# Order of score events and transposed scores in an attention step, on a ring of seven PSUM banks

**Profiler page.** One profiled execution on the slowest core, in us unless ns is written; L12 is line 12 of the kernel. 1 busy time (PEld: TensorE's weight loads), 2 busy tenths in 40 slices (PEclk: granted clock), 3 DMA queues, 4 the chain that ended last, 5 costly groups with the idle time before them and its releaser, 6 DMA issues.

```text
span 1436.9 us, 23251 instructions
## 1 busy us (share of the span) xinstructions
PE 1393.1 (97%) x9220; PEld 994.1 (69%) x9220; DVE 806.3 (56%) x1424; ACT 513.5 (36%) x749; POOL 415.3 (29%) x490
## 2 busy tenths in 40 slices
PE   5899999999999999999999999999999999999999
PEld 4677878778888877555455455454687888888887
DVE  5764444552533286589898898895442232443222
ACT  3452221111211110477777767777311121111110
POOL 3441112763111271723322322341221131121111
PEclk9999999999999999799999999999999999999999
DMA  7336986777575685834334346322056667645653
GB/s 267 147 147 263 337 319 244 288 275 238 192 255 212 206 293 181 243 93 112 93 74 112 91 104 145 87 66 91 12 213 229 234 241 245 247 180 189 247 197 126
DMA packets 78155, 270.66 MB, mean 188 GB/s; under 512 B 14624, under 2 KB 26592, under 8 KB 56544
## 3 DMA queue, kind: packets, MB, share of 16 engines
q1 hardware_dynamic: 58272, 225.90, 45.7%
q0 software_dynamic: 9984, 25.44, 6.9%
q10 hardware_dynamic: 9792, 17.83, 3.7%
HBM read 204.11 MB, written 64.49 MB: 187 GB/s over the span
## 4 chain that ended last, share of the span: by engine, by line
PE 86%; DVE 5%; ACT 2%; POOL 2%; issue 2%; ACTq 1%; DMA 1%; POOLq 0%; DVEq 0%
PE fb L1433 41%; PE fb L1503 16%; PE po L1635 10%; PE fb L1591 7%; PE fb L1617 6%; PE fb L1556 3%; DVE max_half L1213 2%; PE fb L1478 1%; ACTq L1348 1%; POOL gs L991 1%; DMA slot<-slots_scratch 1%; PE fb L1576 1%; ACT probs L1373 1%; DVE xn L1116 0%; DVE slot L1127 0%
## 5 line engine op out<-in xcount | busy, mean ns | idle before, releaser
L1433 PE MATMUL fb<-xh,slot 128*128 128x512 f32 (+1 forms) x1664 | 530.6, 393 | 10.2 <-DVE xl L1122 3.2
L1433 PEld LDWEIGHTS fb<-xh,slot 128*128 128x128 f32 (+1 forms) x1664 | 309.7, 186 | 83.7 <-DVE ub L1132 4.6
L1433 PE MATMUL fb<-xl,slot 128*128 128x512 f32 (+1 forms) x832 | 324.6, 390 | 0.0
L1373 ACT ACTIVATE probs<-fb 128x1024 f32<-128x1024 f32 (+1 forms) x276 | 253.0, 940 | 103.0 <-PE fb L1556 62.6
L1213 DVE TENSOR_REDUCE max_half<-fb 128x1 f32<-128x512 f32 (+2 forms) x448 | 261.0, 642 | 34.0 <-PE fb L1591 25.0
L980 POOL TENSOR_TENSOR gs<-gb,gs 128x512 fp32r<-128x512 f32 (+1 forms) x88 | 113.5, 1290 | 531.2 <-ACT gs L1328 531.1
L1503 PE MATMUL fb<-slot,gs 128*128 128x512 f32 (+1 forms) x1020 | 243.8, 394 | 3.4 <-DVE slot L1127 3.4
L1503 PEld LDWEIGHTS fb<-slot,gs 128*128 128x128 f32 (+1 forms) x1020 | 188.5, 188 | 49.0 <-issue 4.4
L1303 ACT ACTIVATE th<-fb 128x512 f32<-128x512 f32 (+1 forms) x88 | 52.5, 596 | 422.6 <-PE fb L1433 417.7
L1433 PEld LDWEIGHTS fb<-xl,slot 128*128 128x128 f32 (+1 forms) x832 | 155.1, 186 | 33.0
L1132 DVE SCALAR_TENSOR_TENSOR ub<-th,fb 128x512 f32<-128x512 f32 (+1 forms) x88 | 60.5, 687 | 205.4 <-ACT th L1303 205.4
(11 more groups left out here) (92 smaller groups left out, 1256.8 us busy)
## 6 DMA issues: line engine op xcount, KB each, us to landing
slot<-slots_scratch SPq DMA_DIRECT2D x141, 1024.0 KB, 5.7
slots_scratch<-slot SPq DMA_DIRECT2D x17, 1024.0 KB, 3.9
slots_scratch<-stage SPq DMA_DIRECT2D x8, 1024.0 KB, 10.4
o_scratch<-osb POOLq DMA_DIRECT2D x32, 256.0 KB, 3.4
ks<-kh_scratch SPq DMA_DIRECT2D x44, 128.0 KB, 6.1
qs<-qh_scratch POOLq DMA_DIRECT2D x88, 64.0 KB, 2.5
v_scratch<-va SPq DMA_DIRECT2D x16, 272.0 KB, 2.1
vq<-v_scratch POOLq DMA_DIRECT2D x16, 272.0 KB, 7.4
```

Source lines behind the costliest of these rows:

```text
L1373: nc.scalar.activation(pr[g % 2][:, 2 * pair:2 * pair + 2, 0:width], banks[:, a:a + 2, 0:width], ACT.Exp, scale=SCALE).then_inc(ex_ok, 1)
L1433: last = nc.tensor.matmul(bank, w, x, start=i == 0, stop=i == len(pairs) - 1)
```

**Old kernel.**

| what | value |
|---|---|
| median of 3 runs | 1438.16 us (1437.31 to 1445.57) |
| profiled execution: its time, its span | 1438.66 us, 1436.9 us |
| TensorE matmul busy | 1393.1 us, 97% of the span |
| VectorE busy | 806.3 us, 56% |
| ScalarE busy | 513.5 us, 36% |
| 700 to 800 us of the span: TensorE, VectorE, ScalarE busy | 99.68, 89.68, 73.43 us |

**Task.**

```python
x = x + 0.5 * ffn(layernorm(x))        # weights unpacked from 4 bits, SiLU gate
x = x + attention(layernorm(x))
x = x + 0.5 * ffn(layernorm(x))
# attention, 2 batches, 1024 tokens, 32 heads of 16, rotary on q and k:
scores = einsum('bqhd,bkhd->bhqk', xq, xk) * hd ** -0.5
scores = where(causal, scores, -1e30)
out = einsum('bhqk,bkhd->bqhd', softmax(scores), xv) @ wo.T
```

**Patch.** The counts of events in the gaps of the ten steps change. Before, eight of ten steps have one event in gap 0 and one in gap 2; after, eight of ten have none in gap 0, one in gap 1 and one in gap 2. The other two steps have three events, before as after in all: 22 in a quad. The order of the events themselves is the same; the bank of every take follows from the new order by `bank_ring`.

```diff
-EVENTS = [(1, 0, 1), (0, 1, 2), (1, 0, 1), (1, 0, 1), (1, 0, 1), (1, 0, 1), (1, 0, 1), (1, 0, 1), (1, 1, 1), (1, 0, 1)]
+EVENTS = [(0, 1, 1), (0, 1, 1), (1, 1, 1), (0, 1, 1), (0, 1, 1), (0, 1, 1), (0, 1, 1), (0, 1, 1), (1, 1, 1), (0, 1, 1)]
```

**Forecast.** The prediction took a loop through TensorE and VectorE to bound each attention step; costs less gains came to 0.6 us a quad, times 16 about 10 us on 1438, and it forecast 1447 us, range 1430 to 1463.

**Effect.** New time over old: 1.008, so slower.

The kernel now takes 1453.12 us (median of 7 runs, 1448.69 to 1459.11) against 1438.16 us: the ratio over all runs is 1.008, with a 95% interval of 1.0055 to 1.0105. The two medians alone are 15 us, or 1.0%, apart; in 25 more runs the kernel before had a median of 1441.36 us, 11.8 us less than the kernel after. The profiled execution took 1452.74 us with a span of 1451.0 us; before it was 1438.66 and 1436.9.

What follows compares the result with a forecast made beforehand.

Steps and rivals of the forecast that it cites:

- The main cause: Third step of a quad: the second event reuses a bank of that step's first pair and waits for its exponential, 0.3 us.
- The event with four matmuls and masks behind the wait: One step a quad: the delayed event's 0.50 us of matmuls and 0.28 of masks put 0.4 us behind the first reduction's wait.
- A further mask behind the wait: Another step of each quad gains a mask behind the wait for the first reduction, costing 0.25 us.
- The gain from the second pair ahead of the wait: Two steps of a quad, whose masked second pair moves ahead of the first reduction's wait, give back 0.3 us together.
- The loop keeps its length: Attention steps where neither event nor pair has a mask: the loop through TensorE and VectorE stays as long, no cost.
- Both exponentials just hidden from the next step's first pair: The next step's first pair waits for both exponentials, 2.07 us after a 0.5 us matmul: 2.6 of a 2.7 us step.
- The other side, all 14.5 us of the stall won back: Rival: the masked second pair, no longer behind the wait, wins back TensorE's whole 14.5 us wait for row maxima: 1424 us.

**Why the prediction was right in its direction and its size, and wrong in which term carries it.**

1447 us was forecast, 9 us more than before, within a range of 1430 to 1463. The kernel took 1453.12 against 1438.16, ratio 1.008, so slower as forecast, and 6 us above the forecast. The attention works in 16 quads of ten steps. In a step TensorE makes two score pairs for the next step (the first and the second pair, read by ScalarE's exponential), events (scores whose row maxima VectorE takes, or a transpose of the maxima), and the values. The sum a quad was nearly exact, 0.6 us forecast (its terms add up to 0.65) and 0.57 measured (26.55 to 27.12 us, about 9 us in 16). Its terms were not. What the medians differ by beyond that goes with a lower granted clock of TensorE, in the mean 0.988 in seven runs after and 0.991 in 25 before; the prediction did not have it, and whether the change causes it is open.

- **The main cause.** The loss comes from moving the three-event step from the second to the third step of a quad. There pair, event, pair and event take eight banks ahead of the values, on a ring of seven, so the second event gets a bank of the first pair of that same step, and it waits for that pair's exponential. (The other three-event step, the ninth, is safe: its second event is a transpose with one bank, which makes seven, and its interval is 2.92 us in both kernels.) The time from the values of step 2 to those of step 3 goes from 2.63 to 3.08 us, 0.45 of 0.57 us a quad. With only these two counts moved the kernel took 1448.3 us (ratio 1.0043), with them alone put back 1446.13 (1.0026), and with that exponential cut from 0.97 to 0.38 us, TensorE's order unchanged, 1442.61 (0.9997), all against 1441.36 for the kernel before beside them. The prediction had this term, with the reused bank and the exponential, but at 0.3 us, and not as the largest.
- **The event with four matmuls and masks behind the wait: forecast 0.4 us, measured 0.13.** This is the step that failed. The event's matmuls and masks are rows of 0.50 and 0.28 us, and the prediction took about half of their sum as the time by which they hold up the values. The starts tell it better: the three matmuls that go after the wait start at 714.28, their row lasts 0.50 us, and the masks start at 714.51, before it ends. The values start 0.56 us after the wait, against 0.43 for a single matmul. With the fourth step put back the interval was 2.48 us again, so the reason was right and the size three times too large. The Trainium skill, page "TensorE: Matmul & The Clock Gate", section "What happens when you issue a matmul", says that the drain of one matmul overlaps the fill of the next, so that a stream's spacing is shorter than the latency of one. These rows agree in that they overlap by 0.27 us; whether by that drain or because neighbouring matmuls here read different halves of the partitions, they do not tell.
- **A further mask behind the wait: forecast 0.25 us, measured 0.02.** Two things went wrong here. The delayed event has 384 columns where the pair that it replaces has 512, which the prediction did not count; and the mask itself, four small matmuls, is cheaper. In both kernels, from the start of the second matmul behind the wait to the values (medians over 11 quads), it is 0.43 us for 512 columns without a mask, 0.50 with one, 0.445 for 384 columns with one, and, after, 0.56 for the event of four matmuls with one. So a mask costs 0.07 us, and 128 columns 0.055. Part of the mask falls into a gap that is there anyway: without it the values' weights wait 0.24 us behind the last matmul. In the sixth step before (first fence) they show this wait, and after (second fence), with the masks in front, none:

```profile
716.10 0.75 PE L1617 MATMUL fb<-qs,ks 50*128 50x512 f32 x2
716.78 0.13 PEld L1635 LDWEIGHTS po<-probs,vq 128*17 128x17 f32 x8 [0.24 <-issue]
```

```profile
719.41 0.70 PE L1591 MATMUL fb<-xl,xh 48*128 48x384 f32 x2
719.66 0.18 PEld L1591 LDWEIGHTS fb<-xl,xh 48*128 48x128 f32 x1 [0.30 <-DVE max_half L1213]
...
719.67 0.51 PE L1556 MATMUL fb<-edge,pick 64*128 64x64 bf16 x4
720.11 0.13 PEld L1635 LDWEIGHTS po<-probs,vq 128*17 128x17 f32 x8
```

- **The gain from the second pair ahead of the wait: forecast 0.3 us, measured 0.14** (two intervals, 0.08 and 0.06 us shorter). Two others grew by 0.05 and 0.07, which the prediction did not have. The times from the wait to the values above account for all four. In the step that gained 0.08 a mask left the stretch behind the wait (0.50 to 0.43). In the one that gained 0.06 an event of 384 columns took the place of a pair of 512, both masked (0.50 to 0.445), and in the two that lost it was the other way round (0.445 to 0.50). These are readings of the two traces; no run changed a mask or a width alone.
- **The loop keeps its length.** Right: from the event behind the values to the bank that its first reduction frees it is 1.27 us after and 1.28 before, and where neither the event nor the pair has a mask (values of step 4 to 5) the interval is 2.69 us in both kernels. Swapping the event and the pair moves the wait from one waiter to the other.
- **Both exponentials just hidden from the next step's first pair.** Right in the main: from 530 to 975 us the pairs waited 3 times, 0.9 us in all, for exponentials of two banks, and twice, 1.1 us, for some made one bank at a time; before, it was once, 0.5 us.
- **The other side, all 14.5 us of the stall won back.** It did not come: the wait for the row maxima was 18.8 us after, on the event. Even with the three-event step put back the swap brought no gain, 26.68 us a quad against 26.55.

The errors had opposite signs: two costs too large by 0.50 us together, against one too small by 0.15, a gain too large by 0.16 and 0.12 not foreseen, so a quad came out right by chance. TensorE's busy time shows little of the loop: before, it was 99.68 of 100 us from 700 to 800 us, while the weight loads of the second pair waited for VectorE 42 times, 14.5 us in all, from 530 to 960 us; after, it was 97.99. The Trainium skill's page "Trainium Kernel Development and Optimization", section "Performance Expectations", calls matmul busy time a bad metric for how close a kernel is to roofline, since matmuls are pipelined; the 99.68 us agree, as the waits lay inside the busy time.

**What to carry to other kernels.**

When an order of work on a ring of buffers is changed, count for every take who held its buffer last and how long ago that was released, the odd steps first: a step that takes one buffer more than the ring has reuses one of its own and waits for its reader. Measure such a change by the interval between two fixed points of the loop, one value for each position, not by busy shares. Price what falls behind a wait by the starts of the rows that follow, not by the durations of rows: set its columns and masks against those of what it replaces, and ask whether a gap that is there anyway takes part of it up.

**What the runs showed of the hardware that was not expected.**

- The steps are very regular: the same interval in different quads agrees within 0.02 us nearly everywhere but in the first and last quads, while whole runs of one kernel differ by 10 us. A change of 0.13 us a quad, 0.15% of the time, could be read from one trace.
- Four masks of 64 columns, a row of 0.23 us, put the values off by only 0.07 us, and 128 columns less in the last scores brought them 0.055 us forward.
- The spread of whole runs follows the granted clock: before, 1437.64 to 1439.12 us at a mean of 0.995, and 1447.49 and 1449.15 at 0.986 and 0.985. In the profiled run after, the fall came in the step in which TensorE had waited 1.00 us for a row maximum; in that of before it waited 1.23 us at the same place and the clock stayed, so the wait alone does not explain the fall.
